# A kernel of four layers: where the loads of the dense weight's pieces stand in the queue of SyncE in layer 0

**Trace summary.** How to read it: one execution, slowest core, us unless ns; L and a number is a source line. 1 busy time by engine, 2 the same in 40 slices (tenths; PEclk the granted TensorE clock), 3 DMA queues, 4 the chain that set the end, 5 groups by cost and what they waited for, 6 DMA issues and landing times.

```text
span 1906.1 us, 25849 instructions
## 1 busy us (share of the span) xinstructions
PE 1778.4 (93%) x9128; PEld 1476.4 (77%) x9128; DVE 839.0 (44%) x2329; ACT 665.4 (35%) x1237; POOL 58.1 (3%) x99
## 2 busy tenths in 40 slices
PE   5888998978999999999899999999989999999995
PEld 4777777767888888887688888888777888888873
DVE  5154555554333334355543444434564333333327
ACT  2355555433333333334432323323253333332310
POOL 2000000010000000001000000000102000000000
PEclk9799999968999999999999999999998999999996
DMA  6657667438333233314322222222241223222218
GB/s 123 129 127 166 141 151 156 116 86 105 83 80 91 55 91 80 86 46 134 110 76 65 66 75 59 78 64 56 69 117 45 64 77 84 75 80 70 65 43 331
DMA packets 227625, 181.76 MB, mean 95 GB/s; under 512 B 176184, under 2 KB 187672, under 8 KB 227294
## 3 DMA queue, kind: packets, MB, share of 16 engines
q1 hardware_dynamic: 222142, 173.35, 35.8%
q10 hardware_dynamic: 2640, 5.26, 0.9%
q0 software_dynamic: 2768, 2.13, 0.8%
HBM read 108.34 MB, written 42.99 MB: 79 GB/s over the span
## 4 chain that ended last, share of the span: by engine, by line
PE 63%; issue 23%; DVE 5%; SPq 3%; DMA 3%; ACT 2%; POOL 1%; POOLq 0%; DVEq 0%; ACTq 0%
PE ps L1000 54%; PE ps L1815 3%; SPq L1352 3%; DMA filt<-filt 2%; PE ps L1134 2%; PE ps L1086 1%; DVE w_lo L1483 1%; DMA raw<-in_L_ffn_W 1%; DVE x_last L1970 1%; DVE filt L775 0%; POOL limes_rep L1895 0%; PE ps L2027 0%; ACT w_hi L1479 0%; ACT filt L441 0%; PE ps L1835 0%
## 5 line engine op out<-in xcount | busy, mean ns | idle before, releaser
L1000 PE MATMUL ps<-xp_hi,filt 128*128 128x512 f32 x1024 | 336.2, 410 | 18.0 <-DMA filt<-filt 15.8
L1000 PE MATMUL ps<-w_hi,y_hi 128*128 128x512 f32 x768 | 312.5, 407 | 0.0
L1000 PE MATMUL ps<-w_hi,y_lo 128*128 128x512 f32 x768 | 305.4, 398 | 0.0
L1000 PE MATMUL ps<-w_lo,y_hi 128*128 128x512 f32 x768 | 304.7, 397 | 0.0
L1000 PEld LDWEIGHTS ps<-xp_hi,filt 128*128 128x128 f32 x1024 | 192.5, 194 | 62.7 <-DMA filt<-filt 15.2
L764 DVE SCALAR_TENSOR_TENSOR xp_lo<-ps,mods_pair,xp_hi 128x512 fp32r<-128x512 f32 x128 | 96.3, 752 | 276.6 <-ACT xp_hi L431 272.6
L431 ACT ACTIVATE xp_hi<-ps,mods_pair 128x512 fp32r<-128x512 f32 x128 | 88.1, 689 | 360.0 <-PE ps L1000 360.0
L1000 PE MATMUL ps<-xp_lo,filt 128*128 128x512 f32 x512 | 206.3, 403 | 0.0
L447 ACT ACTIVATE y_nat<-ps,mods_pair 128x512 f32<-128x512 f32 x128 | 99.6, 778 | 213.3 <-PE ps L1000 213.2
L1000 PEld LDWEIGHTS ps<-w_lo,y_hi 128*128 128x128 f32 x768 | 145.4, 189 | 35.3
L1000 PEld LDWEIGHTS ps<-w_hi,y_hi 128*128 128x128 f32 x768 | 146.0, 190 | 31.2
(11 more groups left out here) (317 smaller groups left out, 2879.1 us busy)
## 6 DMA issues: line engine op xcount, KB each, us to landing
x_in<-x_state SPq DMA_DIRECT2D x96, 256.0 KB, 3.9
x_res<-x_state SPq DMA_DIRECT2D x48, 512.0 KB, 3.9
x_state<-x_res SPq DMA_DIRECT2D x46, 512.0 KB, 2.9
filt<-filt SPq DMA_DIRECT2D x128, 128.0 KB, 2.7
filt<-filt SPq DMA_DIRECT2D x128, 96.0 KB, 2.5
raw<-in_x SPq DMA_DIRECT2D x16, 512.0 KB, 5.3
x_res<-in_x SPq DMA_DIRECT2D x16, 512.0 KB, 4.3
x_state<-raw SPq DMA_DIRECT2D x16, 512.0 KB, 3.8
```

What stands on the lines that cost most here:

```text
L1000: ins = nc.tensor.matmul(out, st[x0], mv[x1], start=first and t == 0, stop=last and t == 2, **kw)
```

**Old kernel.**

| what | value |
|---|---|
| median of 3 runs | 1902.27 us (1899.55 to 1908.01) |
| profiled execution, its own time | 1907.9 us |
| profiled execution, span | 1906.1 us |
| TensorE matmul busy | 1778.4 us (93% of the span) |
| VectorE, ScalarE busy | 839.0 us, 665.4 us |
| issues of the kernel pieces (L1411) | 16, from 102.0 to 326.3 us |
| their time from issue to landing: min, median, max | 3.0, 7.0, 9.6 us |
| the shifts' time from issue to landing, whole kernel: min, median, max | 2.4, 2.6, 9.3 us |
| the same, from 135 to 330 us (layer 0) | 2.4, 4.8, 7.6 us |

**Computes.**

```
x = x + L0_ffn(L0_cond(x, style))   # adapters with a router, no dense kernel
x = x + L1_ffn(L1_cond(x, style))   # x @ kernel (1024x1024) + bias + adapters
x = x + L2_ffn(L2_cond(x, style))
x = x + L3_ffn(L3_cond(x, style))

# a cond layer: four filters scaled per sample, in a row
s      = style @ mw.T + mb
weight = SCALE * w * s;  weight *= rsqrt(sum(weight * weight) + EPS)
out    = same(x) -> upsample, blur -> same -> blur, downsample   # 64 channels, 3 taps

# L1_ffn needs
base_out = matmul(x, kernel) + bias
```

**Patch.** In layer 0, in the steps with j = 1 that ask for a kernel piece, its two loads are issued behind the four filter shifts of the step and no longer ahead of them. Nothing else is moved, and every wait stays with its DMA.

```diff
             load_residual(sp, l, i, j)
             if more and load_next:
                 sp_load_x(sp, l, n + 3)
+            if more:
+                sp_shift_filter(sp, l, n + 2)
             if l == 0 and load_next and j == 1:
                 load_kernel(sp, i + 2)
-            if more:
-                sp_shift_filter(sp, l, n + 2)
             if l == 1 and j == 1 and more:
                 load_mixed(sp, i + 1)
             if l + 1 == LAYERS and not more:
                 return
             store_x(sp, l, i, j)
```

**After the run.** The edit saved 0.87% of the run time.

The changed kernel takes 1888.95 us (1882.89 to 1897.51, 12 runs) where the kernel before takes 1903.0 us (1898.17 to 1913.11, 12 runs). The ratio is 0.9913, with a 95% interval of 0.9896 to 0.9931: faster by 0.69% to 1.04%, which is 13 to 20 us. The profiled execution has a span of 1883.4 us, against 1906.1 us.

What follows compares the result with a forecast made beforehand. TensorE was taken to bound the kernel, held in layer 0 by the filter shifts. Less waiting (12 to 14 us) and faster matmuls (3 to 5 us) made 16 us, from 1902 to 1886 us, between 1878 and 1896.

Steps and rivals of the forecast that it cites:

- The wait that goes: Layer 0, six steps asking for a kernel piece: most of TensorE's 15.5 us wait for the shifts goes, 12 to 14 us.
- Why the shifts were late: Layer 0's loaded steps: the shifts' packets stand behind the piece's; TensorE starts 2.02 us late in one such step.
- How fast the shifts land: Layer 0: with the piece behind them, the shifts' landing falls to near the kernel's usual 2.6 us.
- The slower matmuls behind the wait: Layer 0: twelve matmuls took 4.61 us against 2.96 us; perhaps three of six steps give back 3 to 5 us.
- The piece in its new place: Layer 0: the piece leaves about 5 us later, lands by 187.3 or 189.9, just in time for ScalarE near 190.4.
- the feared 5 us of delay in each step: Layer 0: piece lands 5 us late for ScalarE's split in six steps, adding 30 us, 1916 us; slower had chance 0.03.
- The forecast's two terms: Layer 0: 12 to 14 us less TensorE waiting for shifts, and 3 to 5 us from faster matmuls behind it.
- the clock term: Layer 0: the twelve matmuls behind the wait run faster, some 3 to 5 us for perhaps three of six steps.
- layers 1 to 3 stay as they are: Layers 1 to 3: no change in time expected there.

**Why the prediction was right, and where a step of it was not.**

**The main cause.** In six steps of layer 0, 512 KB of the dense kernel were asked for 2.4 us ahead of the four filter shifts that TensorE waits for, and the shifts' packets started only when at least 84% of the piece's had. The change sends these bytes after the shifts, into a stretch where nothing waits for them. TensorE's wait for the shifts went from 15.5 to 3.2 us. With each of a piece's two loads cut from 256 to 8 KB in the old place it was 2.9 us and the time 1887.91 us, a ratio of 0.9906 to the kernel before, where the change has 0.9913. So it is the transfer that cost, and nearly all of its cost was won back.

**The wait that goes: right.** The forecast took 12 to 14 of the 15.5 us away by reading six waits against six loaded steps, that is the steps that ask for a piece; 12.3 us went. The six idle times of TensorE before, 2.63, 2.02, 2.44, 2.48, 2.28 and 3.62 us, are 15.5 us together; after, they are 0.25, 0.18, 0.47, 0.45, 1.30 and 0.36 us, and a short one in another step makes 3.2 us.

**Why the shifts were late: right in the order of the packets, wrong if it is read as SyncE's queue.** The forecast read the delay as the shifts' packets standing behind the piece's. The trace has them in that order: from 180 to 181 us of the kernel before 13 of 432 packets are as small as the shifts' (under 512 bytes), from 182 to 183 us 824 of 843. Yet the queue does not set it. With the piece issued at the same time from ScalarE's queue, none of it stood ahead of the shifts in SyncE's; its packets still went first, the kernel took 1907.21 us, a ratio of 1.0011 [0.9993, 1.0029], and the wait was still 13.5 us. The long issue of the third shift, 1.54 us, which the forecast listed as part of its reading, was 0.59 us in that run and nothing was won. So a new place in the queue helped because it moved the piece's issue behind the shifts' in time. Once started, the shifts' packets ran at much the same pace, 843 in one microsecond before and 816 after, so that they were late and not slow.

**How fast the shifts land: mis-sized.** The forecast had them fall to near 2.6 us, the median of the whole kernel. In the loaded steps they fell from 4.3 to 7.6 us (most near 6) to 3.9 to 4.5 us (one step has 5.3 us). In the steps with no piece, before and after alike, they land in 3.6 to 4.2 us where the 1 MB of the next input is issued 4.1 us ahead of the first shift, and in 2.4 to 2.7 us in the one step where it is issued 5.8 us ahead. So the median over four layers left out the input that is on its way here. It cost little, since in five of the six steps TensorE has other work until 0.5 us or less before it can start.

**The slower matmuls behind the wait: right in kind, and likely too small.** The forecast gave 3 to 5 us for three steps, and named no cause. In the two profiled executions the busy time of the matmuls on the shifted filters fell by 7.6 us (from 336.2 + 206.3 to 331.2 + 203.7). It was four steps of six, with a granted clock of 0.63, 0.65, 0.63 and 0.50 over their first matmuls, and the last of them, behind an idle time of 3.62 us, took 5.48 us and not 4.6. After the change the clock is 1.00 behind all six. With the pieces on ScalarE's queue it was again four of six, with 4.2 to 4.6 us for the twelve matmuls. But that the term is over 5 us rests on profiled executions: the timed gain of 13 to 20 us leaves 1 to 8 us beside the 12.2 us of idle time.

**The piece in its new place: right that it is in time, too careful by how much.** The forecast had it land 7.0 to 9.6 us after issue, with a slack of about half a microsecond in the worst case; with its own 1.65 us of faster matmuls, which it left out there, the worst case would have been late. The six moved pieces' loads land in 3.7 to 4.5 us (6.6 to 9.6 us before); in the step shown the piece is asked for at 176.92 and read at 185.57, so some 4 us are to spare, and the feared 5 us of delay in each step did not come about.

**The sum.** The forecast's two terms make 15 to 19 us, of which it took 16 us, down to 1886 us; the medians are 14 us apart and the ratio gives 13 to 20 us. The idle time and the clock give 12.2 + 7.6 = 19.8 us in the profiled pair. So the 16 us lie inside the timed gain, but below what the two terms measure in that pair, with the clock term the one that was low. That layers 1 to 3 stay as they are was right: from layer 1's first convolution (at 423.5 and 401.1 us) to the end the profiled kernels take 1482.6 us before and 1482.3 us after.

**What to carry to other kernels.**

When an engine waits for a small transfer, ask what else is on its way at that moment, in any queue: a transfer with slack is best issued behind the urgent one, and giving it another queue at the same time changed nothing here. Price a shortened wait twice, once by the idle time and once by the slower clock behind it: 12.2 and 7.6 us in the two profiled executions here. And compare a transfer with the same one in a neighbouring step without the suspect, not with the median of the whole kernel: 3.6 to 4.2 us there, where the median is 2.6 us.

**What the hardware showed that was not expected.**

- The packets of two queues went in the order of issue. With the pieces on ScalarE's queue, in the second loaded step all 50 packets from 178 to 179 us were SyncE's (the next input's, of 4 KB), all 534 from 180 to 181 us were ScalarE's (the piece's), and all 786 from 182 to 183 us were SyncE's again (the shifts'). The wait of TensorE was 13.5 us, against 15.5 us with both on SyncE's queue.
- A DMA's issue on SyncE grew from 0.59 us to 1.54 us, and in one step to 3.30 us, when it followed the next input's two loads, a piece's two loads, each of 128 partitions with four runs of 512 bytes, and two shifts. It was 0.59 us with the same bytes in a quarter of the packets, and with the loads on ScalarE's queue. That growth had little to do with the landing: in the second loaded step the first shift of each sample lands in 5.5 to 5.8 us in the two runs without it, and in 5.8 to 6.0 us with it.
- The clock did not fall behind every wait. In the kernel before, after idle times of 2.63 and 2.48 us it stood at 1.00, after 2.02, 2.44, 2.28 and 3.62 us at 0.63, 0.65, 0.63 and 0.50. With the pieces read in runs of 2 KB it stayed at 1.00 after five idle times of 1.62 to 1.96 us and stood at 0.63 after one of 1.98 us; with them on ScalarE's queue it also stood at 0.63 after one of 1.94 us. What decides between them was not settled here.
- The loads got faster by being moved: 6.6 to 9.6 us from issue to landing before, 3.7 to 4.5 us after (the 12 loads of the loop). With the pieces on ScalarE's queue at the old time it was 6.7 to 7.4 us, and with only 8 KB in each load at the old time still 6.0 to 6.5 us. So only some 1 us of their old landing, by the medians of 7.3 and 6.3 us, was for their own bytes; they were issued 1.8 us behind the next input's 1 MB.
